# Two attention phases with queries and keys projected transposed and placed by on-chip DMAs, and one exponential in four cast by DVE in phase two

## The chip, the cores and the metric

One core of a Trainium2 chip runs the whole program. The metric is the device time of one execution in microseconds (us). The engines are PE (TensorE, matrix products, with PEld for its weight loads), DVE (VectorE), ACT (ScalarE), POOL (GpSimd) and SP (SyncE, which here only issues DMAs). Each runs its own instructions in order and waits for the others on semaphores.

## What is computed

Eight sequences of 512 tokens, 128 channels, pass four layers. Cut to what matters here:

```
x = x + attn_a(layernorm(x))   # 16 heads of 64, 4 key/value heads, rotary, causal
x = x + moe(layernorm(x))      # 8 experts, top 2
x = x + attn_b(layernorm(x))   # 16 heads of 64 with own keys and values, full, not causal
x = x + moe(layernorm(x))
attn:  q, k, v = x@Wq, x@Wk, x@Wv ; (attn_a: q, k = rope(q), rope(k))
       y = softmax(q k^T / 8) v ;  out = concat(y) @ Wo
```

## The kernel before

The program has four phases: attention a (phase one), experts, attention b (phase two), experts. Numbers are held as pairs of 16-bit values: a high half (the value rounded to f16) and a low half (what the rounding left).

**Steps and slots.** An attention phase works through batches b of 512 tokens, and in each through four steps g of four heads (`GROUP`), so 32 steps a phase. A step has 16 slots: slot u handles unit u, which is one head h = u // 4 and one tile of 128 keys kc = u % 4. In slot u PE writes the scores of unit u+3 (`AHEAD`) and then mixes unit u: probabilities times values (`pe_mix`, 12 small matmuls when nothing is masked). ACT turns the scores into exponentials twice, once in f32 (`pf`) and once in f16 (`ph`), and the difference `pl` = `pf` - `ph` is taken by `dve_low` on DVE or POOL (`pool_tiles` says for which kc). In phase one the masked part is left out, so units have 512, 384, 256 and 128 query columns.

**Work for later steps.** Between the units each slot has a list of tasks, written out by hand in `first_attention` and `second_attention`; every engine walks the same list and does its part. While step st is mixed, values and the row maxima of the next step n are made, and queries and keys of the step after that, n2. `Q0` to `Q3` project queries and keys of one tile of 128 tokens (tokens on the partitions), `V0` to `V3` the values. In phase one DVE multiplies by cosine and sine (`dve_rope`), POOL adds (L689), ACT takes the high half and POOL the low half (L693, L695). In phase two ACT and DVE take the halves straight from PSUM. The result stands in `tmq` and `tmk`, token by token, and `TQ`, `TK`, `TL` and `TT` turn it into `qt`, `kt` and `tt` by PE transposes (`pe_turn`, L233, eight at a time) and an evacuation on DVE (L644) or ACT (L496).

**The maxima.** `mhq` (head h, query tile q) is a product of high halves on PE (`pe_max_scores`, L262) whose row maximum DVE takes (`dve_max`, L610). Two PSUM banks `mx` alternate, so product k waits for maximum k-2. The maximum is written as one more column beside the low halves in `tmq`, so that the transposes TT carry it along and the second score matmul subtracts it.

**Once a batch.** In the steps with g = 0, `WO` projects the heads' outputs of the batch before (`pe_output`, 64 matmuls of f32 in a row, L333) and DVE adds them to x. `LX`, `XH`, `XL`, `TX` normalize and turn the next batch. Seven batches run in a hardware loop, whose branch stands after a step with g = 0. At the start of the program SP issues two DMAs (L1436) that fill the two buffers `slots_in` in HBM for the expert phases, 17,544 KB each.

Of the kernel before, what the change touches and what calls it, by code (L numbers as in the profile page):

```python
# [15 lines left out]
P = 128  # L16
# [11 lines left out]
VW = HD + 2  # L28

# [31 lines left out]
class Attention:  # L61

# [3 lines left out]

    def __init__(self, name, causal, rotary, kv, tasks, evacuated_by, pool_tiles):
        self.name, self.causal, self.rotary, self.kv = name, causal, rotary, kv

        self.queries_keys = (GROUP + kv) * HD
        self.columns = (GROUP + 2 * kv) * HD
        self.tasks = tasks
        self.evacuated_by = evacuated_by  # L80
        self.pool_tiles = pool_tiles
        self.transposed = [x for u in range(UNITS) for x in tasks[u].split() if x in evacuated_by]

    def order(self, task):
        return self.transposed.index(task)

    def evacuations(self, engine, upto):

        return sum(self.evacuated_by[x] == engine for x in self.transposed[:self.order(upto) + 1])

    def lows(self, on_pool, unit):

        return sum((u % NT in self.pool_tiles) == on_pool for u in range(unit + 1))


def first_attention():
    tasks = ["", "V0 TQ01 V1", "TK01 V2", "YT0 V3 m00",
# [1493 lines left out]
```

## Time and profile before

| | us |
|---|---|
| median of 3 runs | 2503.87 (2503.22 to 2504.39) |
| span of the profiled execution | 2507.9 |
| phase one, from its scale factors to those of the experts | 42 to 936 |
| phase two, likewise | 1216 to 2234 |
| a batch in phase one (four batches, 414.17 to 847.29) | 108.3 |
| a batch in phase two (four batches, 1506.22 to 2004.49) | 124.6 |
| busy in that window of phase one: PE, DVE, ACT, POOL | 81%, 75%, 64%, 51% |
| busy in that window of phase two: PE, DVE, ACT, POOL | 90%, 84%, 80%, 31% |

The span is that of the one profiled execution, 4 us above the median of the three timed runs. Matmuls overlap, so a matmul's duration is longer than the time until the next one starts, and PE's busy share is not its share of full work. Where a number matters, the start of one instruction is subtracted from the start of the next.

### The profile page before, as it was taken

To read this page: it belongs to the slowest core of one execution; us is meant where nothing else is said; L and a number is where in the kernel's file an instruction comes from. 1 tells how busy PE (TensorE), PEld (TensorE's weight loads), DVE (VectorE), ACT (ScalarE), POOL (GpSimd) and SP (SyncE) were. 2 spreads that over 40 slices of the span, in tenths; PEclk is the share of its full clock that TensorE was granted. 3 is DMA by queue.
4 is the path that set the end of the run, shared out by engine and by line. 5 is a ranking of instruction groups with operands and counts; after the bars stand their busy time and mean duration, and the time that the engine had idled before them with its cause. 6 is when DMAs were issued, how large, how long until landed. Compare 5 with 4: busy or idle time off the path is not lost.

```text
span 2507.9 us, 70738 instructions
## 1 busy us (share of the span) xinstructions
PE 1893.8 (76%) x23616; PEld 1398.8 (56%) x23617; DVE 1904.9 (76%) x4703; ACT 1606.5 (64%) x3653; POOL 1049.2 (42%) x1219
## 2 busy tenths in 40 slices
PE   1786878887787871397389898989898989961694
PEld 0565656666665661376156666666666666641573
DVE  4875786778777767576788787878787878867676
ACT  2664665667666660376188787878787878850573
POOL 2554455446445436565033232323232323336463
PEclk9998999999999995699699999999999999985897
DMA  9999100000000002222100000000000000003224
GB/s 252 158 158 160 22 3 3 2 3 2 3 2 3 2 2 91 75 80 74 53 2 2 3 2 3 2 3 2 3 2 3 2 2 2 2 26 97 70 80 134
DMA packets 141784, 99.45 MB, mean 40 GB/s; under 512 B 7665, under 2 KB 134897, under 8 KB 141041
## 3 DMA queue, kind: packets, MB, share of 16 engines
q1 hardware_dynamic: 132208, 75.89, 17.2%
q0 software_dynamic: 9216, 18.96, 2.3%
q8 instruction: 202, 3.31, 0.6%
q14 instruction: 158, 1.29, 0.2%
HBM read 29.47 MB, written 56.97 MB: 34 GB/s over the span
## 4 chain that ended last, share of the span: by engine, by line
PE 33%; DVE 26%; issue 18%; POOL 11%; ACT 7%; DMA 3%; DVEq 1%; SPq 0%; POOLq 0%; ACTq 0%
DVE tmq L610 7%; PE pj L333 5%; POOL qr L689 4%; PE tr L233 4%; DVE pl L555 4%; PE mx L262 3%; PE tr L324 2%; PE pv L1049 2%; POOL slots_in L986 2%; ACT tmk L448 2%; POOL tmq L693 2%; DVE turned L644 2%; PE st L284 2%; PE st L285 2%; ACT ph L428 2%
## 5 line engine op out<-in xcount | busy, mean ns | idle before, releaser
L555 POOL TENSOR_TENSOR pl<-pf,ph 128x512 f16<-128x512 f32 (+2 forms) x512 | 495.5, 972 | 1047.1 <-ACT ph L428 1047.1
L427 ACT ACTIVATE pf<-st 128x512 f32<-128x512 f32 (+3 forms) x1024 | 542.9, 530 | 217.7 <-PE st L285 104.6
L610 DVE TENSOR_REDUCE tmq<-mx 128x1 f16<-128x512 f32 (+3 forms) x1024 | 567.9, 585 | 27.7 <-PE mx L265 24.2
L428 ACT ACTIVATE ph<-st 128x512 f16<-128x512 f32 (+3 forms) x1024 | 546.7, 534 | 0.0
L310 PE MATMUL pv<-vb,ph 128*128 128x66 f16 x3328 | 414.6, 194 | 52.9 <-DVE pl L555 26.9
L313 PE MATMUL pv<-vb,ph 128*128 128x64 f16 x3328 | 414.8, 195 | 0.0
L315 PE MATMUL pv<-vb,pl 128*128 128x66 f16 x3328 | 411.7, 193 | 2.0 <-issue 2.0
L310 PEld LDWEIGHTS pv<-vb,ph 128*128 128x128 f16 x3328 | 316.6, 98 | 163.4 <-issue 38.2
L284 PE MATMUL st<-turned,kt 128*128 128x512 f16 (+3 forms) x1024 | 354.6, 346 | 57.1 <-issue 45.6
L262 PE MATMUL mx<-kt,turned 128*128 128x512 f16 (+3 forms) x1024 | 332.9, 343 | 64.9 <-DVE tmq L610 61.6
L555 DVE TENSOR_TENSOR pl<-pf,ph 128x512 f16<-128x512 f32 (+1 forms) x512 | 364.6, 712 | 10.3 <-ACT ph L428 10.0
L285 PE MATMUL st<-turned,kt 128*128 128x512 f16 (+3 forms) x1024 | 354.2, 346 | 0.8 <-issue 0.8
L313 PEld LDWEIGHTS pv<-vb,ph 128*128 128x128 f16 x3328 | 313.6, 98 | 58.9 <-issue 3.3
L315 PEld LDWEIGHTS pv<-vb,pl 128*128 128x128 f16 x3328 | 315.1, 100 | 0.0
L1192 POOL DMA_INDIRECT returned<-y,to x160 | 164.5, 1028 | 129.8 <-DVE y L1156 100.9
L233 PE MATMUL tr<-ident,tmq 128*128 128x128 f16 x2048 | 162.8, 224 | 18.1 <-POOL tmk L695 14.0
L599 DVE SCALAR_TENSOR_TENSOR vb<-pj,vb 128x64 f16<-128x64 f32 (+1 forms) x256 | 82.2, 321 | 120.6 <-ACT vb L433 115.5
L689 POOL TENSOR_TENSOR qr<-rope 128x320 f32<-128x320 f32 x128 | 118.3, 925 | 124.3 <-DVE rope L581 124.2
L986 POOL DMA_INDIRECT slots_in<-kt,slot x128 | 126.3, 987 | 101.5 <-DVE slot L894 65.6
L262 PEld LDWEIGHTS mx<-kt,turned 128*128 128x128 f16 x1024 | 99.2, 97 | 121.0 <-DVE tmq L610 108.2
L284 PEld LDWEIGHTS st<-turned,kt 128*128 128x128 f16 x1024 | 100.7, 98 | 113.3 <-issue 51.4
L241 PE MATMUL tr<-ident,xn 128*128 128x128 f16 x256 | 27.5, 270 | 161.1 <-DVE xn L528 158.3
(188 smaller groups left out, 4612.8 us busy)
## 6 DMA issues: line engine op xcount, KB each, us to landing
slots_in<-xb SPq DMA_DIRECT2D x2, 17544.0 KB, 183.6
xb<-slots_in SPq DMA_DIRECT2D x80, 129.0 KB
kt<-xn SPq DMA_DIRECT2D x32, 256.0 KB
yt<-returned SPq DMA_DIRECT2D x32, 256.0 KB, 4.3
returned<-y,to POOLq DMA_INDIRECT x160
yt<-in_w_dram SPq DMA_DIRECT2D x1, 2048.0 KB, 13.6
kt<-in_w_dram SPq DMA_DIRECT2D x1, 2048.0 KB, 18.1
slots_in<-kt,slot POOLq DMA_INDIRECT x128, 2.4
```

The source lines that it names most:

```text
L233: last = pe.transpose(m.tr16[:, (j * NT + t) * P:(j * NT + t + 1) * P], src, m.ident16[:, :])
L262: last = pe.matmul(m.mx[:, k % 2, 0:keys], m.qt[par][:, h, qt * P:(qt + 1) * P], m.kt[par][:, 0, hk, 0:keys], start=True, stop=not a.causa ...
L284: pe.matmul(out, m.kt[par][:, 0, hk, keys], m.qt[par][:, h, q0:T], start=True, stop=False, skip_group_check=True)
L285: last = pe.matmul(out, m.kt[par][:, 1, hk, keys], m.tt[par][:, h, q0:T], start=False, stop=not a.causal, skip_group_check=True)
L310: pe.matmul(m.pv[:, h % 2, qt, :], m.ph[:, r, q], v[:, kc, hv, 0:VW], start=first, stop=False, skip_group_check=True)
L313: pe.matmul(m.pv[:, h % 2, qt, 0:HD], m.ph[:, r, q], v[:, kc, hv, VW:VW + HD], start=False, stop=False, skip_group_check=True)
L315: last = pe.matmul(m.pv[:, h % 2, qt, :], m.pl[:, r, q], v[:, kc, hv, 0:VW], start=False, stop=(kc == NT - 1), skip_group_check=True)
L427: act.activation(m.pf[:, r, q0:T], m.st[:, u % 2, q0:T], ACT.Exp, scale=HD ** -0.5)
L428: act.activation(m.ph[:, r, q0:T], m.st[:, u % 2, q0:T], ACT.Exp, scale=HD ** -0.5).then_inc(s.exped, 1)
L555: dve.tensor_tensor(m.pl[:, r, q0:T], m.pf[:, r, q0:T], m.ph[:, r, q0:T], ALU.subtract)\
L610: dve.tensor_reduce(m.tmq[n.g % 2][:, qt, h, P:P + 1], m.mx[:, k % 2, 0:(qt + 1) * P if a.causal else T], AX.X, ALU.max).then_inc(s.max_ta ...
L689: pool.tensor_tensor(m.qr[:, t % 2, :, :], m.rope1[:, :, :], m.rope2[:, :, :], ALU.add)\
```

## The change

- **Projections transposed.** Queries and keys are projected with the weights as the stationary operand, so that channels come out on the partitions and all 512 tokens along the row. One projection `P0` to `P4` (phase one) or `P0` to `P3` (phase two) is three 512-column matmuls and covers a pair of heads, or in phase one the pair with its halves swapped for the rotary sum. Weights and rotary tables are laid out for it on the host. The results go to the banks `pj`, `mx` 0 and `mx` 1 in turn.
- **Splitting.** `Hi` takes the high half `eh` on ACT, `Li` the low half `el`: on DVE from PSUM in phase two, on POOL in phase one, behind DVE's products `Ci` (512 columns each) and POOL's sums `Si`.
- **Placing.** SP copies the halves on the chip to where the score matmuls want them: for each head one DMA that writes `eh` twice and one for `el` (`sp_place_queries`), and three for each head's keys (`sp_place_keys`). The transposes TQ, TK, TL, TT and their evacuations go away.
- **Maxima.** They go to `maxes`; `M0`, `M1` turn them with four small matmuls each, ACT copies two rows (`N0`, `N1`) and a DMA places them. The second score matmul has 65 rows instead of 128.
- **Low halves and casts.** In phase one POOL takes kc 0 and 1 and DVE kc 2 and 3 (before: POOL 1 and 3). In phase two POOL takes all 16 of a step (before: 8), and for kc = 3 ACT makes only the f32 exponential; DVE casts it.
- **Values** are projected in one (phase one) or two pieces. **The output projection** is cut into `W0` to `W3` of 16 matmuls in slots 5 to 8.
- **The fill of `slots_in`** is cut into 34 pieces a buffer, one at the top of each step of SP's program in the attention phases.

Core of the diff:

```diff
-    tasks = ["V0", "TQ01 V1 TK01 V2", "YT0 m00 V3", "TQ23 m01",
-             "YT1 m02 m03", "TK23 m10 WO", "TX m11", "m12 TL01 m13 LX Q0",
...
-    return Attention("b", False, False, GROUP, tasks, by, (1, 2))
+    tasks = ["m00 V0", "m01 U0 m02", "m03 Z0 Y0", "m10 K0 V1 m11", "m12 U1 Y1", "m13 Z1 K1 m20 W0",
+             "M0 m21 m22 W1", "N0 m23 TX m30 W2", "m31 XK m32 W3", "m33 WA P0",
+             "H0 P1", "L0 H1 P2 M1", "L1 H2 P3 N1 LX", "L2 H3 XH", "L3 XL", ""]
+    return Attention("b", False, False, GROUP, 4, ["pj", 0, 1, "pj"], 2, tasks, (), (3,), ())
...
+    tasks = ["V0 H2", "L2 m00 U0", "m01 Z0 Y0", "m02 m03 K0", "m10 m11 Y1", "m12 m13 K1 W0",
+             "m20 M0 m21 W1", "m22 N0 m23 TX W2 W3", "XK m30 m31 WA P0", "m32 C0 m33",
+             "S0 P1 P2 LX", "C1 H0 C2 M1 P3", "S1 L0 P4 N1 C3 XH", "H1 C4", "L1 S2 XL", ""]
+    return Attention("a", True, True, 1, 5, ["pj", 0, 1, "pj", 0], 1, tasks, ("H2", "L2"), (), (2, 3))
...
+    pe.matmul(out, w[:, 0, :], m.xt[:, 0, :], start=True, stop=False)
+    pe.matmul(out, w[:, 0, :], m.xt[:, 1, :], start=False, stop=False)
+    pe.matmul(out, w[:, 1, :], m.xt[:, 0, :], start=False, stop=True).then_inc(s.projected, 1)
...
+    if qt == 0:
+        per = 16 * (2 if a.kv == 1 else 5)
+        wait(pe, s.placed[h], n.count(per, per))
...
-    act.activation(m.pf[:, r, q0:T], m.st[:, u % 2, q0:T], ACT.Exp, scale=HD ** -0.5)
-    act.activation(m.ph[:, r, q0:T], m.st[:, u % 2, q0:T], ACT.Exp, scale=HD ** -0.5).then_inc(s.exped, 1)
+    last = act.activation(m.pf[:, r, q0:T], m.st[:, u % 2, q0:T], ACT.Exp, scale=HD ** -0.5)
+    if kc not in a.cast_on_dve:
+        last = act.activation(m.ph[:, r, q0:T], m.st[:, u % 2, q0:T], ACT.Exp, scale=HD ** -0.5)
+    last.then_inc(s.exped, 1)
...
+def sp_place_queries(sp, m, s, x, p, i):
+    par = x.g % 2
+    for j in range(2):
+        h, half = 2 * p + j, slice(j * HD, (j + 1) * HD)
+        sp.dma_start(m.turned[0:HD, :, par, h, :], m.eh[half, i:i + 1, :].to_broadcast([HD, 2, T]))\
+          .then_inc(s.placed[h], 16)
+        sp.dma_start(m.qt[par][HD:P, h, :], m.el[half, i, :]).then_inc(s.placed[h], 16)
...
+def sp_step(sp, m, a, s, g, slots_in, st, main=True, prep=True, queries=True):
...
+    n, n2 = st.next(), st.next().next()
+    zero_piece(sp, m, g, slots_in, st.b * STEPS + st.g + 2)
+    if a.rotary and prep:
...
+        wait(sp, s.split_low, n.count(3, 3))
+        sp_place_queries(sp, m, s, n, 1, 2)
+    if prep:
+        sp_place_rows(sp, m, s, n, 0)
+    if a.rotary and queries:
+        wait(sp, s.split_low, n2.count(3, 1))
+        sp_place_keys(sp, m, a, s, n2, 0, 0)
+    if prep:
+        sp_place_rows(sp, m, s, n, 1)
+    if a.rotary and queries:
+        wait(sp, s.split_low, n2.count(3, 2))
+        sp_place_queries(sp, m, s, n2, 0, 1)
+    elif queries:
+        for p in range(2):
+            wait(sp, s.p_free, n2.count(a.projections, 2 * p + 2))
+            sp_place_queries(sp, m, s, n2, p, 2 * p)
+            sp_place_keys(sp, m, a, s, n2, p, 2 * p + 1)
```

What moves in the programs, at the three places that matter below. SP, before: its whole program from the last loads on to the first expert phase; it issues nothing in phase one.

```order
L1430 DMA b<-in_b_dram 128x32
L1431 DMA bg<-in_bg_dram 128x8
L1432 DMA b<-in_b_dram 128x1024
L1436 DMA slots_in<-xb 128x272x258 x2
L968 DMA kt<-xn 128x4x256 x4
```

SP, now: the first part of one step of phase two, up to the placement of heads 0 and 1 of step n2 (`rows` are the turned maxima).

```order
L723 DMA slots_in<-nothing 128x8x258
L718 DMA turned<-rows 1x2x512 x2
L700 DMA turned<-eh 64x2x512
L702 DMA turned<-el 64x512
L700 DMA turned<-eh 64x2x512
L702 DMA turned<-el 64x512
L711 DMA kt<-eh 64x512
L712 DMA kt<-eh 64x512
L713 DMA kt<-el 64x512
L711 DMA kt<-eh 64x512
L712 DMA kt<-eh 64x512
L713 DMA kt<-el 64x512
```

The row DMAs of the maxima stand ahead of ten placements, and the seventh of the ten is the last that head 0 waits for; ten more follow for heads 2 and 3.

PE, before: phase two, the tasks of slot 1 (`tmq` and `tmk` hold the halves token by token).

```order
L58 REGISTER_ALU
L233 MATMUL tr<-ident,tmq 128x128 x8
L191 MATMUL pj<-wb,xt 128x256
L192 MATMUL pj<-wb,xt 128x256
L193 MATMUL pj<-wb,xt 128x256
L58 REGISTER_ALU
L233 MATMUL tr<-ident,tmk 128x128 x8
```

PE, now: phase two, the tasks of slot 0, which follow the mix of unit 0.

```order
L60 REGISTER_ALU x2
L249 MATMUL mx<-kt,turned 128x512
L60 REGISTER_ALU
L219 MATMUL pj<-wb,xt 128x256
L220 MATMUL pj<-wb,xt 128x256
L221 MATMUL pj<-wb,xt 128x256
```

The transposes are gone, and the first product for the maxima (L249, `m00`) has moved up to slot 0; it is the instruction that waits for the placements of head 0.

DVE, before: phase two, the end of slot 7 and the first half of slot 8 (L590 and L592 split a tile of queries and keys).

```order
L590 SCALAR_TENSOR_TENSOR tmq<-pj,tmq 128x4x64
L592 SCALAR_TENSOR_TENSOR tmk<-pj,tmk 128x4x64
L565 RECIPROCAL rs<-pv 128x4
L58 REGISTER_ALU
L567 TENSOR_TENSOR y<-pv,rs 128x4x64
L58 REGISTER_ALU
L610 TENSOR_REDUCE tmq<-mx 128x1
L58 REGISTER_ALU
L555 TENSOR_TENSOR pl<-pf,ph 128x512
```

DVE, now: phase two, from the last maximum (slot 9) to slot 12.

```order
L593 TENSOR_REDUCE maxes<-mx 128x1
L60 REGISTER_ALU
L572 SCALAR_TENSOR_TENSOR el<-pj,eh 128x512
L60 REGISTER_ALU
L547 RECIPROCAL rs<-pv 128x4
L60 REGISTER_ALU
L549 TENSOR_TENSOR y<-pv,rs 128x4x64
L60 REGISTER_ALU
L572 SCALAR_TENSOR_TENSOR el<-mx,eh 128x512
```

All sixteen maxima are now taken by slot 9, no low half `pl` stands on DVE, and the second split (L1, the last row) is what lets SP place heads 0 and 1.

## Rows read from the trace of the kernel before

**Rows 1.** The page: the span, and part 1, each engine's busy time.
```profile
span 2507.9 us, 70738 instructions
...
PE 1893.8 (76%) x23616; PEld 1398.8 (56%) x23617; DVE 1904.9 (76%) x4703; ACT 1606.5 (64%) x3653; POOL 1049.2 (42%) x1219
```

**Rows 2.** Windows of four batches each, phase one and phase two.
```profile
core 0: us, PE busy (x) PEld busy (x) DVE busy (x) ACT busy (x) POOL busy (x), PEclk, DMA share, GB/s
414.17:847.29 433.12, 352.75 (x4641) 274.01 (x4641) 324.52 (x798) 278.32 (x773) 222.98 (x320) 0.96 0.01 3
...
1506.22:2004.49 498.27, 449.75 (x5667) 312.98 (x5666) 417.35 (x829) 400.56 (x789) 153.83 (x128) 0.98 0.01 2
```

**Rows 3.** Chain that ended last: start us, us, what (x64 is the output projection).
```profile
207.20 8.94 issue
...
414.17 7.35 PE pj L333 x64
...
434.61 2.36 issue
...
847.29 7.35 PE pj L333 x64
...
1506.22 7.14 PE pj L333 x64
...
1779.25 2.60 issue
...
2004.49 7.14 PE pj L333 x64
```

**Rows 4.** Timeline inside phase two: start us, us, engine, line, operation.
```profile
1602.06 0.61 PE L233 MATMUL tr<-ident,tmk 128*128 128x128 f16 x8
...
1602.51 0.38 PE L262 MATMUL mx<-kt,turned 128*128 128x512 f16 x1
...
1602.72 0.38 PE L284 MATMUL st<-turned,kt 128*128 128x512 f16 x1
...
1603.15 0.19 PE L310 MATMUL pv<-vb,ph 128*128 128x66 f16 x1
...
1603.52 0.38 PE L262 MATMUL mx<-kt,turned 128*128 128x512 f16 x1
...
1604.36 0.60 ACT L427 ACTIVATE pf<-st 128x512 f32<-128x512 f32 x1
...
1604.86 0.59 ACT L428 ACTIVATE ph<-st 128x512 f16<-128x512 f32 x1
...
1604.89 1.88 DVE L610 TENSOR_REDUCE tmq<-mx 128x1 f16<-128x512 f32 x3
```

**Rows 5.** Groups by line and form in the window of phase two.
```profile
L610 DVE TENSOR_REDUCE tmq<-mx 128x1 f16<-128x512 f32 x256 | 167.7, 685 | 0.7
...
L555 POOL TENSOR_TENSOR pl<-pf,ph 128x512 f16<-128x512 f32 x128 | 153.8, 1210 | 344.4 <-ACT ph L428 344.4
...
L555 DVE TENSOR_TENSOR pl<-pf,ph 128x512 f16<-128x512 f32 x129 | 100.7, 781 | 0.0
```

**Rows 6.** Groups by line and form in the window of phase one.
```profile
L689 POOL TENSOR_TENSOR qr<-rope 128x320 f32<-128x320 f32 x64 | 59.7, 933 | 38.0 <-DVE rope L581 38.0
...
L578 DVE TENSOR_TENSOR rope<-pj,cos 128x320 f32<-128x320 f32 x64 | 31.0, 484 | 5.7 <-POOL qr L689 4.4 <-issue 1.4
```

**Rows 7.** Chain around the first block load of the expert phase.
```profile
1038.99 2.10 DMA xb<-slots_in
```

**Rows 8.** SyncE's issues of that load: ns minimum, median, maximum.
```profile
L1009 SPq DMA_DIRECT2D xb<-slots_in x80: 372/373/415, 1039.0 to 2455.1; - x80
```

**Rows 9.** DMA issues: KB each, median us to landing.
```profile
yt<-returned SPq DMA_DIRECT2D x32, 256.0 KB, 4.3
```

**Rows 10.** SyncE's timeline at the start: start us, us.
```profile
20.34 119.25 SPq L1436 DMA_DIRECT2D slots_in<-xb  x2
```

**Rows 11.** Window during the loading of the weights; last column GB/s.
```profile
10.00:20.00 10.00, 0.00 (x0) 0.00 (x0) 2.33 (x2) 4.25 (x2) 0.00 (x0) 1.00 1.03 426
```

More of the change, by code:

```diff
@@ L28 @@
 VW = HD + 2
+MAXES = 32
+WEIGHTS = 5
 class Step:
@@ L79, in __init__ @@
         self.tasks = tasks
[L80 to L93, printed above, removed]
@@ L214, in pe_turn @@
[L214 to L234 removed]
+        self.late = late
@@ new lines, in __init__, with casts, lows, bank_before @@
+        self.cast_on_dve, self.low_on_dve = cast_on_dve, low_on_dve
+        self.splits = 3 if rotary else 4
+    def casts(self, unit):
+        return sum(u % NT in self.cast_on_dve for u in range(unit + 1))
+    def lows(self, on_dve, unit):
+        return sum((u % NT in self.low_on_dve) == on_dve for u in range(unit + 1))
+    def bank_before(self, i):
+        same = [k for k in range(i) if self.banks[k] == self.banks[i]]
+        return same[-1] if same else None
+    def last_in(self, bank):
+        return max(k for k in range(self.projections) if self.banks[k] == bank)
@@ new lines, in every_step, with bank @@
+def every_step(eng, step, ends):
+    step(Step(-1, STEPS - 2), main=False, prep=False)
+    step(Step(-1, STEPS - 1), main=False)
+    step(Step(0, 0))
+    with eng.Fori(0, B - 1) as b:
+        for g in range(1, STEPS):
+            step(Step(b, g))
+        step(Step(b + 1, 0))
+    for g in range(1, STEPS):
+        step(Step(B - 1, g), prep=(g < STEPS - 1), queries=(g < STEPS - 2))
+    ends(Step(B - 1, STEPS - 1))
+def bank(m, where):
+    return m.pj[:, :] if where == "pj" else m.mx[:, where, :]
@@ new lines, in pe_values @@
+def pe_values(pe, m, a, s, n, i):
+    if i == 0:
+        wait(pe, s.p_free, n.count(a.projections, a.last_in("pj") + 1))
+    else:
+        wait(pe, s.v_free, n.count(a.values, i))
+    wide, tiles = a.kv * HD, NT // a.values
+    w = m.w[a.name][:, :, n.g, a.projections * P:a.columns]
+    for k in range(tiles):
+        tile = slice((i * tiles + k) * P, (i * tiles + k + 1) * P)
+        out = m.pj[:, k * wide:(k + 1) * wide]
+        pe.matmul(out, m.xt[:, 0, tile], w[:, 0, :], start=True, stop=False)
+        pe.matmul(out, m.xt[:, 1, tile], w[:, 0, :], start=False, stop=False)
+        last = pe.matmul(out, m.xt[:, 0, tile], w[:, 1, :], start=False, stop=True)
+    last.then_inc(s.v_projected, 1)
@@ L267, in pe_max_scores, with pe_turn_max @@
     last.then_inc(s.max_scored, 1)
+def pe_turn_max(pe, m, a, s, st, n, p, main):
+    wait(pe, s.max_taken, n.count(UNITS, UNITS // 2 * (p + 1)))
+    if p == 0 and main and not st.is_first():
+        wait(pe, s.y_kept, st.previous().count(2, 2))
+    elif p == 0:
+        wait(pe, s.max_kept, n.count(2, 0))
+    elif main and st.g == 2 and not st.is_last_batch():
+        wait(pe, s.x_kept, st.b + 2)
+    else:
+        wait(pe, s.max_kept, n.count(2, 1))
+    for t in range(NT):
+        last = pe.matmul(m.tr32[0:MAXES, t * P:(t + 1) * P], m.maxes[:, p, t, :], m.ident16[:, :],
+                         start=True, stop=True)
+    last.then_inc(s.max_turned, 1)
 def pe_scores(pe, m, a, s, st, u):
@@ L408, in ends @@
     def ends(last):
+        wait(pe, s.v_free, last.count(a.values, a.values))
+        wait(pe, s.max_kept, last.count(2, 2))
         for p in range(2):
@@ L705, with attention_sp @@
+def attention_sp(sp, m, a, s, g, slots_in):
+    every_step(sp, lambda st, **k: sp_step(sp, m, a, s, g, slots_in, st, **k), lambda last: None)
 EXPERTS, HIDDEN, TOP = 8, 512, 2
```

542 lines of the change are left out of this document (255 added, 287 removed), and 3 rows, old and new, of the table tasks.

## The prediction

> **What bounds the kernel now.** I read the page first: no engine is busy for more than 76% of the span [rows 1], so the reader should look for the phase in which one is, and for what stands between the engines. The windows of four batches come next [rows 2]. A batch takes 433.12/4 = 108.3 us in phase one and 498.27/4 = 124.6 us in phase two. Phase two is the tight one: PE, DVE and ACT are busy for 90%, 84% and 80%, POOL for 31%. In phase one all four leave room (81, 75, 64 and 51%), so there it is the order of dependent pieces that sets the time. The chain that ended last then shows two things that occur once a batch: the output projection, 7.35 us in phase one and 7.14 us in phase two during which PE serves nobody else, and an "issue" of 2.36 and 2.60 us at the loop's branch [rows 3]. Without them a step takes (108.3 - 7.35 - 2.36)/4 = 24.6 us in phase one and (124.6 - 7.14 - 2.60)/4 = 28.7 us in phase two.
>
> What PE would need without any wait comes from starts in the timeline [rows 4]: a 512-column matmul every 0.21 us (I use 0.215), twelve mixing matmuls in 0.37 us, eight transposes in 0.45 us. A step of phase two is 32 score matmuls (6.9), 16 for the maxima (3.4), 16 mixes (5.9), projections (2.6 + 1.3), eight groups of eight transposes (3.6) and the turning of y (0.9), together 24.6 us. So 4.1 us of the 28.7 are waits, with DVE and ACT nearly as full.
>
> **Phase two, step by step.** Removed on PE: 3.6 us of transposes. Added: eight small matmuls, as one group at most 0.45. Projections keep their columns (12 x 512 and 12 x 256). PE's bare need falls to 21.4 us. DVE loses eight low halves of 781 ns and five evacuations of 1,024 columns, which I price like a 512-column maximum, 685 ns [rows 5]. It gains four casts, for which no row exists: between nothing and the 781 ns of a subtraction of the same size; I take 0.4. A maximum starts every 0.6 us [rows 4]. DVE then needs some 18 us, and the price of the cast moves nothing. ACT's exponentials start 0.50 us apart [rows 4]; with 28 of them and ten copies of 0.6 us it needs about 20 us. POOL takes 16 low halves at 1,210 ns [rows 5], 19.4 us, three slots ahead of use. PE stays the fullest, and the in-order walk sets the rest. I walk it, with 0.8 us a slot for two scores and a mix, 0.65 us a projection, 1.05 us for two exponentials, 0.6 us for a copy.
>
> *Slots 9 to 0*, clock at PE's start of slot 9. P0 ends at 1.7, ACT does H0 by 4.0 behind two units, L0 by 4.8, P1 ends 3.1, H1 5.6, L1 6.4. PE enters slot 12 at 4.8 and slot 13 at 6.25. ACT in slot 12 has one exponential, H2 and N1, and ends at 7.3. Only then SP can issue the rows of the maxima, which stand ahead of the placements. One issue costs SP 0.37 us [rows 8], I take 0.4: the rows and seven placements start within 2.8 us after 7.4, so the last one that head 0 needs starts at 10.2. The nearest row for issue to landing is 2.10 us, for 129 KB [rows 7]; these have 64 or 128 KB. It lands at 12.3 to 12.6. PE, held by ACT (exponentials of units 16 and 17), is at m00 at 10.65. **So m00 stalls by about 2 us in each step**; slot 1 begins at 13.4.
>
> *Slots 1 to 8.* No transposes; PE and DVE alternate on the maxima, two a slot, 0.65 us each on DVE. By the same walk slot 1 ends at 1.2, slot 3 at 4.8, slot 5 at 7.5, slot 7 at 11.0 and slot 8 at 12.5. A step is 13.4 + 12.5 = 25.9 us against 28.7: -2.8. The four pieces W0 to W3 still take PE's 7.1 us, but fill some 0.8 us of waits a batch: -0.2 a step. 32 steps: **-96 us**.
>
> **Phase one.** PE's transposes fall from 40 to 8 small ones (-1.8 us) while projections go from 4,608 to 8,448 columns (+1.6 us at 0.215 for 512): nothing. DVE's products are 512 columns wide; 320 cost 484 ns [rows 6], so six of about 0.69 replace eight of 0.48. POOL's sum of 320 columns costs 933 ns [rows 6]; for 512 I take 1.3 us, bounds 0.93 and 1.5. The chain is P2, C2, S1, H1, L1 and a placement, where L1 stands behind the low half of unit 17 on POOL. Walking as above from slot 8: C0 delays the last maximum and with it P2, which ends at 5.9; S1 ends 8.0, H1 10.4, unit 17's low half 12.2, L1 13.4; two placements land at 16.2. PE stands at m00 from 13.0: **3.2 us of stall**. Slots 1 to 7 take another 7.7 us, and DVE's lag adds 0.45: 24.4 against 24.6. With the cut output projection -0.2 more, 32 steps: **-14 us**.
>
> **Once only.** The fill of `slots_in` took SP 119.25 us for two issues [rows 10] and kept the DMA engines busy through the first batches. The one "issue" at the loop's branch in that time is 8.94 us instead of 2.36 [rows 3]: **-6 us**. The weights and tables are 0.9 MB larger, at 426 GB/s [rows 11]: **+2 us**.
>
> **What the new DMAs do to the branch.** They land beside SP's piece of the fill at the top of each step, and the branch stands right there. A piece is 1/34 of a buffer, 119.25/68 = 1.75 us of issue. How much of the 6.6 us extra at the branch [rows 3] returns is unknown: bounds 0 and 6.6 us at 14 branches (0 to 92). I take 1 us, nearest to the quiet case because the engines have pauses: **+14 us**. Stalls at m00 may lower the granted clock, which is 0.96 and 0.98 in the windows [rows 2]: **+4 us**, bounds 0 and 30.
>
> **Sum.** -96 - 14 - 6 + 2 + 14 + 4 = -96 us. Against the profiled execution's 2507.9 us span this gives 2412; that execution stands 4 us above the median of the runs, 2503.9, so I predict 2408.
>
> The Trainium skill ("DMA: Bandwidth & Descriptors", Anatomy of one DMA) puts one DMA at about 2.0 us fixed plus its bytes at 436 GB/s, for another issuing path. For 128 KB that is an estimate of 2.3 us where the row of 129 KB shows 2.10; by the page both stalls would be 0.2 us longer, 64 x 0.2 = 13 us in all, 2421.
>
> **Rivals.**
> - *The placements land late, and the kernel is slower.* Each step waits on a pile of 64-row DMAs. The forecast has 96 us to lose over 64 steps: it decides when head 0's last DMA lands 1.5 us later than assumed, 3.6 us after its issue. For it: a 256 KB load takes 4.3 us [rows 9], and 16 engines also get the pieces of the fill. Against: these are 64 to 128 KB, and 129 KB took 2.10. At 4.3 us it is 64 x 2.2 = 141 us more: 2549. Chance 0.12.
> - *The placements are hidden.* If ACT or PE reach m00 later than my walk says, the stall was not there to pay and the step is shorter than my sum of both. Half of both stalls gone is 32 x (1.0 + 1.6) = 83 us: 2325. Chance 0.17.
> - *The branch or the clock costs its bound.* 92 + 30 instead of 18: 2512 at most, half of it 2460. Chance 0.08.
> - *POOL becomes the bound.* In phase two 19.4 us of 25.9, in phase one 4 x 2.2 + 3 x 1.3 + 3 x 1.2 = 16.3 of 24.4, but bunched in slots 9 to 14, where it is the chain. At 1.5 us a sum and a split held up by one more low half, 1.5 us a step in phase one: 2456. Chance 0.10.
> - *The forecast*, 2350 to 2445: chance 0.53.
>
> **How the numbers follow.** 0.2% of this kernel, 5 us, is what a measurement can tell from no change. The late placements and the worst of the branch reach above 2509: slower 0.12; within 5 us 0.02; faster 0.86. The range reaches from the hidden placements, 2315, to the branch and POOL cases, 2475; outside lie most of the late case and the far end of the hidden one.
>
> **What would show it.** PE's wait at the first product of the maxima (L249) on a DMA: about 2 us in each step of phase two and 3 us in phase one. A batch of phase two at 113 us and of phase one at 107 us. No L233 rows; POOL near 60% busy in phase two's window with no PE wait on it; the "issue" at the branch at 3 to 4 us. I am wrong if issue to landing of the placements is above 3.6 us, if PE's wait in phase one names POOL's sum or split rather than the DMA, or if a batch of phase two stays above 120 us.

## The result and the profile after

| | before | now |
|---|---|---|
| median, us | 2504.13 (2503.22 to 2507.34, 4 runs) | 2655.28 (2643.47 to 2662.9, 4 runs) |
| ratio | 1 | 1.0591, 95% interval 1.0563 to 1.062 |
| phase one, us | 894.1 | 980.2 |
| phase two, us | 1018.3 | 1082.9 |
| the two expert phases, us | 279.9 and 273.5 | 279.9 and 274.6 |

The change makes the kernel 5.9% slower. Forecast were 96 us less; measured are 151 us more, outside the range. Phase one lost 86 us and phase two 65, and nothing moved elsewhere. (A phase runs from the start of ACT's scale factors, `std`, to that of the next.)

The page of the changed kernel, against [rows 1]:

```profile
span 2661.1 us, 65284 instructions
...
PE 1913.7 (72%) x20896; PEld 1318.5 (50%) x20897; DVE 1624.4 (61%) x3967; ACT 1381.1 (52%) x3045; POOL 1385.7 (52%) x1280
```

Windows of four batches, phase one and phase two, columns as in [rows 2]:

```profile
442.06:926.76 484.70, 366.76 (x4176) 262.78 (x4176) 301.96 (x669) 249.31 (x644) 249.41 (x225) 0.89 0.20 52
...
1476.94:2009.35 532.41, 443.67 (x4769) 283.76 (x4769) 299.44 (x589) 316.06 (x612) 292.95 (x257) 0.88 0.26 65
```

A batch takes 121.2 us in phase one (before 108.3, forecast 107) and 133.1 in phase two (before 124.6, forecast 113). DVE's and ACT's work has shrunk as forecast and POOL is far from full, so no engine became the bound. The granted clock (the share of TensorE's full speed that it was given, the column behind POOL's) says more: 0.89 and 0.88 where it was 0.96 and 0.98. Of the 65 us that phase two lost, the waits of its window tell the first part. The columns: engine, line and releaser, then us in total, times, longest us.

```profile
PE mx L249 <- DMA kt<-el: 44.3, 16, 3.8
PE st L285 <- issue: 15.7, 4, 4.1
...
ACT pf L397 <- PE st L286: 216.4, 160, 6.1
...
POOL pl L537 <- DVE ph L525: 145.5, 64, 6.3
...
SPq L718 <- ACT rows L429: 274.1, 32, 12.2
```

PE waits at m00 (L249) for a placement in each of the 16 steps, 2.8 us on average, and everybody behind it waits in turn. SP itself waits for the rows of the maxima (L718), with the placements queued behind them. In phase one the same wait stands in 12 of 16 steps, 2.9 us each:

```profile
PE mx L249 <- DMA turned<-el: 35.1, 12, 3.1
PE mx L204 <- DVE maxes L593: 19.0, 16, 1.2
```

Here is one such stall from close by. SyncE's timeline in phase two, from the row of the maxima to the seventh placement, the last that head 0 needs (start us, us, instruction):

```profile
1694.12 0.61 SPq L718 DMA_DIRECT2D turned<-rows  x1
1694.89 0.67 SPq L700 DMA_DIRECT2D turned<-eh  x1
1695.61 0.79 SPq L702 DMA_DIRECT2D turned<-el  x1
1696.44 0.61 SPq L700 DMA_DIRECT2D turned<-eh  x1
1697.09 0.60 SPq L702 DMA_DIRECT2D turned<-el  x1
1697.74 0.60 SPq L711 DMA_DIRECT2D kt<-eh  x1
1698.38 0.60 SPq L712 DMA_DIRECT2D kt<-eh  x1
1699.02 0.60 SPq L713 DMA_DIRECT2D kt<-el  x1
```

PE's timeline at the same place; the bracket is the idle time before and its releaser:

```profile
1696.61 0.39 PE L285 MATMUL st<-turned,kt 128*128 128x512 f16 x1 [0.50 <-ACT ph L399]
1696.83 0.38 PE L286 MATMUL st<-turned,kt 65*128 65x512 f16 x1
...
1697.39 0.19 PE L314 MATMUL pv<-vb,pl 128*128 128x66 f16 x1
1701.07 0.61 PE L249 MATMUL mx<-kt,turned 128*128 128x512 f16 x1 [3.48 <-DMA kt<-el]
...
1702.75 0.63 PE L285 MATMUL st<-turned,kt 128*128 128x512 f16 x1
1703.17 0.63 PE L286 MATMUL st<-turned,kt 65*128 65x512 f16 x1
...
1706.94 0.38 PE L285 MATMUL st<-turned,kt 128*128 128x512 f16 x1
1707.15 0.38 PE L286 MATMUL st<-turned,kt 65*128 65x512 f16 x1
```

Three things are to be read here. The seventh placement starts 4.90 us after the row DMA, not 2.8, because SP takes 0.64 us from one issue to the next, and 0.72 to 0.83 us for the first three. (Over the 31 such stretches of phase two it is 4.6 to 6.0 us, 4.95 on average.) It lands 2.05 us later, as forecast. And behind the stall the same pair of score matmuls starts 0.42 us apart where it started 0.22 apart before: PE went from the higher level of its clock (2.4 GHz) to the lower (1.2 GHz) in the 3.5 us that it stood, and its work behind the stall takes twice as long, until by 1706.94 the starts are 0.21 us apart again.

The rows of single instructions: SyncE's issue of the heads' keys, queries and rows (ns minimum, median, maximum), and the median us from issue to landing:

```profile
L713 SPq DMA_DIRECT2D kt<-el x160: 588/597/749, 57.3 to 2334.8; - x160
...
L700 SPq DMA_DIRECT2D turned<-eh x256: 606/617/1942, 57.9 to 2329.9; - x128
...
L718 SPq DMA_DIRECT2D turned<-rows x128: 581/634/733, 68.2 to 2349.7; - x128
...
L723 SPq DMA_DIRECT2D slots_in<-nothing x68: 388/409/3035, 21.8 to 2350.3; - x68
...
turned<-eh SPq DMA_DIRECT2D x256, 128.0 KB, 2.4
kt<-eh SPq DMA_DIRECT2D x320, 64.0 KB, 2.0
turned<-el SPq DMA_DIRECT2D x256, 64.0 KB, 2.1
```

The groups whose price had been estimated: POOL's low half and DVE's cast in phase two, POOL's sum in phase one.

```profile
L537 POOL TENSOR_TENSOR pl<-pf,ph 128x512 f16<-128x512 f32 x257 | 294.1, 1157 | 239.5 <-DVE ph L525 145.5 <-ACT ph L399 94.0
...
L525 DVE CAST ph<-pf 128x512 f16<-128x512 f32 x64 | 26.7, 418 | 1.5 <-ACT pf L397 1.5
...
L655 POOL TENSOR_TENSOR rope<-rope 128x512 f32<-128x512 f32 x32 | 41.7, 1304 | 14.6 <-DVE rope L567 14.6
```

**PE's time, split.** To see what the slow clock takes I went through the starts of all matmuls in each window. The usual gap behind a matmul of a line and width is its bare need; a gap up to about twice that counts the excess as slow clock, a longer one as idle. Us per batch:

| | bare | slow clock | idle | batch |
|---|---|---|---|---|
| phase one before | 75.2 | 4.8 | 28.3 | 108.3 |
| phase one now | 75.2 | 9.9 | 35.8 | 121.2 |
| phase two before | 104.2 | 4.4 | 15.9 | 124.6 |
| phase two now | 92.3 | 14.3 | 26.5 | 133.1 |

(The split leaves up to 0.3 us a batch unplaced, and some short waits of PE count as slow. The granted clock bounds it: 0.88 over 133.1 us means 32 us a batch at the lower level, which is half the higher, so PE can lose at most 16 us there, and the split has 14.3; for phase one the bound is 13 us and the split has 9.9.) The change took 11.9 us a batch off PE in phase two and nothing off it in phase one, both as forecast. It then gave back more in idle time and slow clock: in eight batches of each phase 8 x (5.1 + 9.9) = 120 us more of slow clock, and 8 x (7.5 + 10.6) = 145 us more idle, against 8 x 11.9 = 95 us less work. (That makes 170 where the phases lost 151: four batches stand for all eight. Drawing the line between slow and idle elsewhere moves the 120 to between 110 and 140 us.)

### The profile page after: what moved, and what is told of

Its sections match the earlier page's. It is cut to its first block, busy times and chain, and to the rows that moved or that the text cites. A ratio compares the mean times of both kernels' runs of the same rounds, so it can differ in the third digit from the quotient of the medians.

```text
span 2661.1 us, 65284 instructions
## 1 busy us (share of the span) xinstructions
PE 1913.7 (72%) x20896; PEld 1318.5 (50%) x20897; DVE 1624.4 (61%) x3967; ACT 1381.1 (52%) x3045; POOL 1385.7 (52%) x1280
## 4 chain that ended last, share of the span: by engine, by line
PE 43%; issue 18%; POOL 11%; DVE 11%; SPq 6%; DMA 6%; ACT 4%; DVEq 1%; POOLq 0%; ACTq 0%
PE mx L249 6%; PE pj L331 4%; PE st L285 4%; POOL pl L537 4%; PE st L286 4%; DVE maxes L593 3%; DMA kt<-el 3%; POOL el L662 2%; PE pv L1101 2%; POOL slots_in L1038 2%; PE pv L314 2%; PE pv L309 2%; PE pv L312 2%; POOL rope L655 2%; PE tr L322 2%
## 5 line engine op out<-in xcount | busy, mean ns | idle before, releaser
L537 POOL TENSOR_TENSOR pl<-pf,ph 128x512 f16<-128x512 f32 (+1 forms) x768 | 849.0, 1117 | 925.8 <-ACT ph L399 647.5
L593 DVE TENSOR_REDUCE maxes<-mx 128x1 f16<-128x512 f32 (+3 forms) x1024 | 577.9, 589 | 604.8 <-PE mx L249 334.4
L249 PE MATMUL mx<-kt,turned 128*128 128x512 f16 (+3 forms) x1024 | 360.3, 383 | 192.5 <-DMA kt<-el 94.5
L399 ACT ACTIVATE ph<-st 128x512 f16<-128x512 f32 (+3 forms) x896 | 455.7, 509 | 0.0
L285 PE MATMUL st<-turned,kt 128*128 128x512 f16 (+3 forms) x1024 | 376.6, 368 | 95.5 <-ACT ph L399 50.2
L314 PE MATMUL pv<-vb,pl 128*128 128x66 f16 x3328 | 429.9, 198 | 16.8 <-issue 16.8
L286 PE MATMUL st<-turned,kt 65*128 65x512 f16 (+3 forms) x1024 | 376.9, 368 | 0.0
L312 PEld LDWEIGHTS pv<-vb,ph 128*128 128x128 f16 x3328 | 326.3, 101 | 67.6 <-issue 15.9
L314 PEld LDWEIGHTS pv<-vb,pl 128*128 128x128 f16 x3328 | 324.0, 102 | 17.8 <-issue 17.8
L249 PEld LDWEIGHTS mx<-kt,turned 128*128 128x128 f16 x1024 | 99.9, 103 | 255.2 <-DMA kt<-el 84.2
L537 DVE TENSOR_TENSOR pl<-pf,ph 128x256 f16<-128x256 f32 (+1 forms) x256 | 121.7, 476 | 63.9 <-ACT ph L399 63.9
L655 POOL TENSOR_TENSOR rope<-rope 128x512 f32<-128x512 f32 (+1 forms) x96 | 123.8, 1289 | 53.9 <-DVE rope L567 27.9
L286 PEld LDWEIGHTS st<-turned,kt 65*128 65x128 f16 x1024 | 107.0, 104 | 52.8 <-issue 7.8
L1101 PE MATMUL pv<-w,turned 128*128 x640 | 114.3, 273 | 18.7 <-issue 15.2
```

The costliest lines, as they stand in the source:

```text
L249: last = pe.matmul(m.mx[:, k % 2, 0:keys], m.qt[par][:, h, qt * P:(qt + 1) * P], m.kt[par][:, 0, hk, 0:keys], start=True, stop=not a.causa ...
L285: pe.matmul(out, m.kt[par][:, 0, hk, keys], m.qt[par][:, h, q0:T], start=True, stop=False, skip_group_check=True)
L286: last = pe.matmul(out, m.kt[par][0:HD + 1, 1, hk, keys], m.tt[par][0:HD + 1, h, q0:T], start=False, stop=not a.causal, skip_group_check=True)
L312: pe.matmul(m.pv[:, h % 2, qt, 0:HD], m.ph[:, r, q], v[:, kc, hv, VW:VW + HD], start=False, stop=False, skip_group_check=True)
L314: last = pe.matmul(m.pv[:, h % 2, qt, :], m.pl[:, r, q], v[:, kc, hv, 0:VW], start=False, stop=(kc == NT - 1), skip_group_check=True)
L399: last = act.activation(m.ph[:, r, q0:T], m.st[:, u % 2, q0:T], ACT.Exp, scale=HD ** -0.5)
```

## The experiments

All ratios are to the kernel before, timed on the same chip. The first theory is that the stall at m00 is what went wrong, and that the clock multiplies it. The rivals are the casts and the cut fill, which the change also brought.

**SP's order in phase two.** The rows of the second pair no longer stand ahead of the placements, and head 0's five copies go before head 1's.

```diff
-    if prep:
+    if a.rotary and prep:
         sp_place_rows(sp, m, s, n, 1)
...
-            sp_place_queries(sp, m, s, n2, p, 2 * p)
-            sp_place_keys(sp, m, a, s, n2, p, 2 * p + 1)
+            if queries:
...
+                for j in range(2):
+                    sp_place_queries(sp, m, s, n2, p, 2 * p, (j,))
+                    sp_place_keys(sp, m, a, s, n2, p, 2 * p + 1, (j,))
+            if prep and p == 0:
+                sp_place_rows(sp, m, s, n, 1)
```

> The changed kernel, but in phase two SP places heads 0 and 1 before the rows of the second pair of maxima, and all five copies of head 0 before those of head 1; nothing else is changed. Theory P (the placement chain SP-DMA-m00 is what makes phase two slow): the last copy that m00 waits for is issued some 3 us earlier (one row issue and two placements of 0.64 us each fewer ahead of it, and no wait for N1, about 1.1 us). The stall at m00 of 3.5 us falls below 1 us, PE keeps its clock, and a step of phase two loses 2.5 to 4 us: 80 to 130 us, a ratio of 0.95 to 0.97 to the changed kernel. Phase one stays. Rival Q (PE's stall only covers for an exponential or low half that is late as well): the wait moves to the scores or the mix behind it, and less than 30 us are won.

Measured: 2510.21 us (2508.6 to 2513.01), ratio 1.0031 (1.0019 to 1.0044). That is 145 us faster than the changed kernel and more than I had expected. Only phase two moved, from 1082.9 to 935.8 us, which is 82.5 less than before the change. Its window and PE's wait at m00:

```profile
1560.70:2016.82 456.12, 408.17 (x4768) 267.83 (x4768) 300.34 (x589) 314.89 (x612) 292.37 (x257) 0.98 0.30 76
...
PE mx L249 <- DMA kt<-el: 7.8, 10, 1.5
```

A batch takes 114.0 us and the clock is at 0.98 again. The engines do the same work as in the changed kernel: SP's order alone made the loss of phase two, and hid a gain behind it.

**The two halves of that edit.** First only the rows go behind, then only the heads are put in order.

```diff
 rows only:
-    if prep:
+    if a.rotary and prep:
         sp_place_rows(sp, m, s, n, 1)
...
             sp_place_keys(sp, m, a, s, n2, p, 2 * p + 1)
+            if prep and p == 0:
+                sp_place_rows(sp, m, s, n, 1)
...
 heads only:
+                for j in range(2):
+                    sp_place_queries(sp, m, s, n2, p, 2 * p, (j,))
+                    sp_place_keys(sp, m, a, s, n2, p, 2 * p + 1, (j,))
```

> One half of the order of phase two: the rows of the second pair of maxima are issued behind the placements of heads 0 and 1, while head 0 and head 1 are still mixed in their order. In the changed kernel the second split is ready at 1693.0 us and the first placement is issued at 1694.9, so the stall at m00 (3.5 us) should shrink by 1.9 us. If a stall costs its own length, the kernel is 32 x 1.9 = 60 us faster than the changed one. If the granted clock is what multiplies it, and the shorter stall of 1.6 us no longer brings the clock down, it is up to 110 us faster, and the sum of this run and of heads only differs from the 145 us that both together gave.

> The other half: the rows stay ahead, but all five copies of head 0 go before those of head 1, so that head 0 waits for the fifth instead of the seventh: 2 x 0.64 = 1.3 us less stall, 2.2 us left. If a stall costs its own length: 41 us faster than the changed kernel. If the clock still falls behind a stall of 2.2 us, no more than that; if not, up to 90.

Measured: rows only 2562.21 us (2559.8 to 2563.25), ratio 1.0237 (1.0213 to 1.0262), 93 us faster than the changed kernel; heads only 2585.77 (2581.28 to 2589.08), 1.0328 (1.0301 to 1.0355), 70 us faster. Each gives more than the 60 and 41 us that were expected if a stall costs its own length; by the table below the stalls got 6.3 and 5.5 us a batch shorter, 50 and 44 us in eight batches. The parts add up to 163 us where both together gave 145, and so do the shorter stalls: 11.8 us a batch against 9.1. Windows of five batches and the wait, rows only:

```profile
1458.09:2055.34 597.25, 519.91 (x5961) 339.29 (x5961) 373.38 (x736) 393.82 (x765) 365.86 (x321) 0.96 0.29 73
...
PE mx L249 <- DMA kt<-el: 23.8, 16, 2.6
```

And heads only:

```profile
1462.79:2077.14 614.35, 533.05 (x5960) 345.04 (x5960) 373.84 (x736) 394.55 (x765) 365.92 (x321) 0.94 0.28 70
...
PE mx L249 <- DMA kt<-el: 28.1, 15, 2.6
```

With the changed kernel this gives four points of one curve, per batch of phase two:

| | stall at m00, us | clock | batch, us |
|---|---|---|---|
| both | 2.0 | 0.98 | 114.0 |
| rows only | 4.8 | 0.96 | 119.4 |
| heads only | 5.6 | 0.94 | 122.9 |
| changed kernel | 11.1 | 0.88 | 133.1 |

From end to end 9.1 us more of stall cost 19.1 us: 2.1 us for each.

**Dummy matmuls during the wait.** Twelve 512-column matmuls on data that is there, ahead of m00's wait, keep PE busy while the placements are as late as in the changed kernel. This separates the clock from the wait.

```diff
+    if k == 0:
+        for _ in range(12):
+            pe.matmul(m.mx[:, 0, :], m.ident16[:, :], m.w["b"][:, 0, 0, 0:T], start=True, stop=True,
+                      skip_group_check=True)
     if k == 0 and a.kv == 1:
         wait(pe, s.keys_placed, n.count(3 * 16, 3 * 16))
```

> The changed kernel with twelve extra matmuls of 512 columns, 2.6 us, on PE ahead of the wait for the placements in each step of both phases; their result is overwritten by m00. Theory C (the stalls cost twice, once as wait and once as the half clock that the trace shows for 6.8 to 10.2 us after most of them): the granted clock in the windows of four batches rises from 0.89 and 0.88 to 0.95 or more, and the kernel gets faster by 50 to 120 us although PE does more. Rival (the clock only falls while PE has nothing to do anyway, and nothing behind it is bound by PE): no change or some us slower.

Measured: 2562.97 us (2561.1 to 2567.8), ratio 1.0248 (1.0231 to 1.0265), 92 us faster than the changed kernel although PE does 12 x 64 matmuls more. Its windows of phase one and two:

```profile
430.04:894.62 464.58, 382.86 (x4369) 259.89 (x4369) 301.89 (x669) 248.39 (x644) 249.57 (x225) 0.97 0.21 54
1555.11:2052.91 497.80, 449.08 (x4960) 283.56 (x4961) 298.46 (x589) 314.34 (x612) 292.50 (x257) 0.98 0.28 70
```

In phase two the batch falls from 133.1 to 124.4 us: 8.7 us is the clock, net of what the dummies cost where they outlast the wait. The 10.4 us from there to the 114.0 of the right order is the wait itself. By the split of PE's time slow clock falls from 14.3 to 5.8 us. In phase one the batch falls by 5.1 us; half of that is another effect (the shifted program, below).

**The cast back on ACT.**

```diff
-    return Attention("b", False, False, GROUP, 4, ["pj", 0, 1, "pj"], 2, tasks, (), (3,), ())
+    return Attention("b", False, False, GROUP, 4, ["pj", 0, 1, "pj"], 2, tasks, (), (), ())
```

> The changed kernel, but ACT makes the f16 exponential of kc = 3 itself again, as before the change, and DVE casts nothing. Theory P: ACT waits for scores for over 200 us in four batches of phase two, so the four exponentials of 0.5 us a step disappear in its waits: ratio 0.995 to 1.005. Rival (the cast is what the change gains by or loses by): over 1% either way; slower if ACT is close to the path, faster if DVE's cast delays POOL, which waits for it 145 us in four batches.

Measured: 2658.4 us (2655.23 to 2660.61), ratio 1.0626 (1.0608 to 1.0644); a batch of phase two takes 133.1 us, as in the changed kernel. The cast on DVE costs and gives nothing here: both engines had room. Whether it does in the order without the stall, where less slack is left, was not run.

**The fill in two DMAs at the start again.** The pieces go away; `slots_in` is zeroed ahead of the phases, in SP's queue, with the changed kernel's source `nothing`.

```diff
-    zero_piece(sp, m, g, slots_in, st.b * STEPS + st.g + 2)
...
+            for s in experts:
+                sp.dma_start(s.slots_in.rearrange("(j p) c -> p j c", p=P),
+                             m.nothing[:, 0:1, :].to_broadcast([P, SLOTS // P, ROW])).then_inc(g.zeroed, 16)
```

> The changed kernel with the two fills of slots_in issued at the start as before, instead of 68 pieces among the steps. Theory P: the pieces cost little, 0.4 us of SP's time a step where SP waits anyway; without them the branch's pause may get shorter, but the first batches lie beside the full transfer again and their placements land late, so 0 to 20 us slower in all, and the batches of the later windows change by less than 1 us. Rival (the pieces on the DMA engines are what delays the placements or the fetch of instructions): the batches of the later windows get over 3 us shorter, 40 us or more in all.

Measured: 2848.0 us (2843.17 to 2851.36), ratio 1.1374 (1.1356 to 1.1393). I had not seen what is queued behind: SyncE's timeline at the start, and PE's longest wait.

```profile
24.93 111.72 SPq L1490 DMA_DIRECT2D slots_in<-nothing  x1
136.69 111.94 SPq L711 DMA_DIRECT2D kt<-eh  x1
248.67 0.72 SPq L712 DMA_DIRECT2D kt<-eh  x1
...
PE mx L249 <- DMA turned<-el: 277.4, 26, 201.0
```

The first placement stands behind 35 MB of fill, and PE waits for it for 201 us, which accounts for the 193 us more than in the changed kernel. The later batches (122.0 and 132.2 us) change by less than 1 us and the stops behind the branch stay (3.2 to 3.9 us). So the pieces cost the path at most 1 us a batch, and from this queue placements are possible only because the fill had been cut. Before, SP issued nothing in phase one and its queue could stay full.

**The same for phase one.** To SP's new order in phase two comes: H1 and L1 moved up to slot 12, and heads 0 and 1 placed ahead of the second pair's rows.

```diff
-             "S0 P1 P2 LX", "C1 H0 C2 M1 P3", "S1 L0 P4 N1 C3 XH", "H1 C4", "L1 S2 XL", ""]
+             "S0 P1 P2 LX", "C1 H0 C2 M1 P3", "S1 L0 P4 N1 H1 L1 C3 XH", "C4", "S2 XL", ""]
...
     if a.rotary and queries:
         wait(sp, s.split_low, n2.count(3, 2))
         sp_place_queries(sp, m, s, n2, 0, 1)
+    if a.rotary and prep:
+        sp_place_rows(sp, m, s, n, 1)
```

> The kernel with SP's new order in phase two (e1_sp_order), and now phase one too: H1 and L1, the split of heads 0 and 1, stand in slot 12 instead of 13 and 14, so on POOL ahead of the low halves of units 16 and 17, and SP places heads 0 and 1 ahead of the second row copy. Theory P (in phase one as well m00 waits for a chain that is only badly ordered): the placement is issued 2.5 to 3 us earlier, the wait of 2.9 us at m00 mostly goes, the granted clock of the window of phase one rises from 0.89 to 0.94 or more, and phase one (980 us) gets 80 to 120 us shorter: 2390 to 2430 us in all. Rival L (POOL is the bound there: the low halves that stand behind L1 now come late, and PE waits for them in the mix): under 30 us.

Measured: 2457.66 us (2449.2 to 2459.85), ratio 0.9838 (0.9814 to 0.9862): faster than the kernel before, but short of what I expected. Phase one goes from 976.7 to 922.8 us, its batch from 120.1 to 113.4. The stall is nearly gone, the batch is not where the forecast had it with a stall of 3.2 us a step:

```profile
418.31:871.95 453.64, 356.16 (x4176) 251.51 (x4177) 318.72 (x669) 246.94 (x644) 251.60 (x225) 0.93 0.22 56
...
PE pv L309 <- DVE pl L537: 7.7, 4, 1.9
PE mx L249 <- DMA turned<-el: 5.8, 9, 1.3
...
PE pv L309 <- POOL pl L537: 4.7, 8, 0.8
```

So the first theory holds, and a part of the rival with it: PE now waits 12.4 us in four batches for low halves in the mix, where it was 1.9 us in the changed kernel. How much the earlier split and how much SP's order gave was not separated.

**Dummy matmuls on top of it**, six in phase one and three in phase two.

> e5_phase1 with extra matmuls ahead of the wait for the placements, six in a step of phase one and three in phase two (512 columns, overwritten by m00). Theory C+P: where the stall is gone there is little left to keep warm; 0 to 15 us either way against e5_phase1. If half clock is still frequent in e5_phase1 for the short stalls that are left, 20 us or more faster.

Measured: 2468.79 us (2464.84 to 2472.97), ratio 0.9874 (0.9847 to 0.9902), 11 us slower. The clock of phase one rises only from 0.93 to 0.95 and that of phase two does not rise (0.97 for 0.98): with the stall gone they save little and cost their own time.

**The output projection in one piece** (with SP's new order in phase two, phase one as changed).

```diff
-             "m20 M0 m21 W1", "m22 N0 m23 TX W2 W3", "XK m30 m31 WA P0", "m32 C0 m33",
+             "m20 M0 m21", "m22 N0 m23 TX", "XK m30 m31 WA P0", "m32 C0 m33",
```

(W0 to W3 all stand in slot 5 then, and likewise in phase two.)

> e1_sp_order with the output projection in one piece again, 64 matmuls in a row in slot 5, in both phases. The prediction gave the cut 0.2 us a step, 13 us in all: 5 to 20 us slower than e1_sp_order. Rival (the cut is the gain, since the other engines starve for 7 us otherwise): 40 us or more slower. Rival (it does nothing, as DVE and ACT have slack): within 3 us.

Measured: 2528.85 us (2525.8 to 2529.82), ratio 1.0118 (1.0092 to 1.0143). Against 1.0031 that is 0.9%, 22 us; the profiled spans are 17 us apart. The forecast had 13 us for this step (0.2 us in each of 64).

**The last maximum ahead of C0.** In phase one P2 waits for the bank that m33's maximum frees, 1.2 us in each step.

```diff
-"m32 C0 m33"
+"m32 m33 C0"
```

> e5_phase1 with the last maximum m33 ahead of the rotary products C0 in slot 9 of phase one. The trace of the changed kernel shows PE waiting 1.2 us a step at P2 for that maximum. If P2 and with it C2, S1, H1, L1 are on the path, up to 1.2 us a step, 38 us in all, are won; but C0, S0 and P3 come 0.7 us later. Theory P: 10 to 30 us faster than e5_phase1. Rival (after e5_phase1 the chain has slack, or S0 in front of S1 on POOL eats the gain): within 5 us.

Measured: 2444.74 us (2441.88 to 2447.04), ratio 0.9782 (0.9757 to 0.9808), 13 us faster by the medians. The profiled phase one is only 9 us shorter, though 1.2 us in 32 steps would be 38. The wait for the maximum is gone, but PE waits more for ACT's exponentials (23.9 us in four batches for 15.2) and 5.0 us for DVE's products, and the clock is at 0.91 for 0.93.

**The program shifted.** In phase one PE stops once a batch, in the middle of a mix, for nothing that the trace shows. As a stop of every batch this is new with the change. The changed kernel's two waits of that kind, whole run:

```profile
PE st L285 <- issue: 44.0, 12, 4.1
...
PE pv L314 <- issue: 16.8, 6, 3.0
```

Six small matmuls in each step of phase one shift what lies behind them in PE's program.

```diff
+    if k == 0 and a.rotary:
+        for _ in range(6):
+            pe.matmul(m.mx[:, 0, 0:64], m.ident16[:, :], m.w["b"][:, 0, 0, 0:64], start=True, stop=True,
+                      skip_group_check=True)
```

> The best version so far (2445 us in another run) with six 64-column matmuls ahead of m00 in phase one only, which shift PE's program. They cost 6 x 0.03 = 0.2 us a step, 6 us in all. PE stops once a batch for 2.7 to 3.0 us in the middle of a mix (wait for nothing, 16.8 us in six executions) in every version whose PE program has the changed kernel's length, and not in the two with dummy matmuls. If that stop hangs on where the instructions lie, it goes away: 11 us faster than the best version. If it was the clock or the placements that took it away there, it stays: 6 us slower.

Measured: 2433.09 us (2426.44 to 2441.96), ratio 0.9736 (0.9706 to 0.9765), by the ratios 12 us faster than the version above. The row of L314 is gone, phase one falls from 913.9 to 896.0 us. The clock (0.93 for 0.91) and the wait for placements (5.5 us in four batches for 4.7) are nearly as they were, so the stop goes with PE's program and not with these. That the place of the instructions decides, rather than the running of six more, is the likelier reading and was not separated.

**The second split one slot later.** H1 and L1 stand in slot 13, the rest as shifted.

```diff
-"S1 L0 P4 N1 H1 L1 C3 XH", "C4"
+"S1 L0 P4 N1 C3 XH", "H1 L1 C4"
```

> As the shifted version, but the second split of phase one (H1, L1) stands in slot 13 instead of 12. ACT waits there for POOL's sum (52.9 us in four batches), and PE for ACT's exponentials right behind. If this wait is what keeps phase one at 112.5 us a batch, the later place gives up to 13 us a batch back, at most 100 us; if the placements are what counts, they come about 1.2 us later, m00 stalls by 2.4 instead of 1.2 us in each step, and with the clock it is 30 to 60 us slower than the shifted version.

Measured: 2422.19 us (2418.36 to 2446.89), ratio 0.9708 (0.9648 to 0.9768). The runs overlap with those of the shifted version, and phase one is the same (898.1 us). Neither expectation held. PE waits longer for the placement, and less for ACT's exponentials, which is no gain: 4.3 us a batch more at m00 cost nothing here, so the 2.1 us for each us is the price of phase two alone. Waits of PE in four batches, first shifted:

```profile
PE st L289 <- ACT ph L403: 24.7, 28, 2.1
...
PE mx L253 <- DMA turned<-el: 5.5, 9, 1.2
```

Then with the later split:

```profile
PE mx L253 <- DMA turned<-el: 22.6, 20, 2.1
PE st L289 <- ACT ph L403: 14.5, 28, 0.7
```

This version is the fastest that I ran: 2.9% faster than the kernel before, with phase one at 898.1 us (before 894.1) and phase two at 927.3 (before 1018.3).

## Why the prediction was wrong

**What failed first: the clock.** "Stalls at m00 may lower the granted clock", the prediction says, and puts that at +4 us, bounds 0 and 30. By the split of PE's time slow clock costs 120 us more than before over both phases, and the dummy matmuls win 92 us net back, some 17 of them by the shift. The stall had been forecast at 2 and 3.2 us in 64 steps, and I priced each at its length. The curve above shows 2.1 us for each us. The Trainium skill ("TensorE: Matmul & The Clock Gate", HAM oscillation — how this bites in real kernels) tells of just this: a wait for a DMA in every tile of work can bring the slow clock back every time, so that its price is paid again in each. The trace agrees: 0.42 us between the starts of 512-column matmuls behind the stall shown, 0.22 ahead of it, and a granted clock of 0.88 over four batches with one such stall in every step. Even with SP as quick as assumed the forecast would have missed: the rows-only version stalls less (1.2 us a step) than the 2 us of my walk and takes 119.4 us a batch, not 113.

**What failed second: SP's issues.** "I take 0.4" from the row of a load from HBM [rows 8]. A copy on the chip takes SP 0.60 to 0.63 us, and at least 0.64 from one to the next, at each of the three sizes: 64 x 512, twice that, or two rows of 2 KB in all. From the row DMA to the start of the seventh placement it was 4.90 us in place of 2.8. PE was ready 3.47 us behind the row DMA (my walk: 3.25) and the landing took 2.05 us (2.10): both of these terms held. The stall of that step was 3.5 us, 2.8 on average, for the 2 forecast. The Trainium skill ("Perfetto Trace Analysis", What "DMA-bound" means) counts the issuing engine's track among the things that can bound a kernel, when it is solid with issues; SP's track is solid from 1694 to 1708 us in the step shown, while the DMA share of the window is 0.26.

**The rival with the right sign** was late placements, at 0.12, and it had the wrong mechanism: it decided at a landing of 3.6 us, and the landings took 2.0 to 2.4 by their medians. The condition that told was the other one that I named: a batch of phase two above 120 us. I should have given SP's order a rival of its own, for ten issues behind one wait stood in the rows of the program.

**Phase two, the rest.** The sum of -96 us for its steps is nearly what the right order gives (-82.5 for the whole phase). PE's bare need fell by 11.9 us a batch, forecast 4 x 3.15 = 12.6. The batch was 114.0 for 113. That is partly luck: the walk had 2 us of stall in each step and no slow clock, that version has 0.5 us of stall and 5.7 us a batch of slow clock.

**Phase one.** The stall is nearly what I forecast, 2.9 us in three of four steps for 3.2, and PE's bare need did not move, as I had it. The idle time is right too: in a step, without the output projection and the stops at and behind the branch, PE idles (35.8 - 6.4)/4 = 7.4 us; the walk's 24.2 us less a bare need of 17.0 make 7.2. What the walk lacked is the slow clock, 9.9/4 = 2.5 us a step, of which the step before already had 1.2. I compared a walk at full clock with a measured step. With the second stop (2.8 us a batch) this makes up nearly all of the 14 us by which the batch missed. The three edits of phase one (placements and split earlier, m33, the shift) took 977 down to 896 us, 2 us above before; so in none of the orders tried does the change gain anything in phase one, where PE's bare need did not fall. The forecast of -14 us had no source but the walk (and the rounded figures printed there, 32 x 0.4, make 12.8).

**Small terms.** The branch: PE's stop there grew by 0.5 to 0.6 us, forecast 1; the second stop of 2.8 us was not foreseen, 17 us in all. The piece of 8.94 us at one branch [rows 3] is gone with the whole fill; the longest stop is now 4.1 us (-6: about right). The weights moved the start of phase one from 42.0 to 43.5 us (+2: right). Casts at nothing: right. POOL's sum at 1.3: 1.304 measured, the cast at 0.4: 0.418. POOL is busy for 55% of phase two's window, and PE never waits for it there. The cut output projection is worth 17 to 22 us, forecast 13 by its 0.2 us in 64 steps.

**Open.** Why the mean clock in phase one stays at 0.91 to 0.94 when the stalls are short; and what decides the place of the second stop. A version with the placements issued from two engines was not tried.

## What to carry to other kernels

When work moves from a busy engine to a queue of DMAs, count the issues in a row behind the last wait ahead of them, price each by a row of the same kind (on the chip, from HBM), and put first what is needed first: here the order of ten issues was worth 145 us of 2655. Price a repeated stall of TensorE not at its length but with the slower matmuls behind it, 2.1 us for each us in phase two, and never set a walk at full clock against a measured step: split the measured one first into bare need, slow clock and idle time. And where an engine's bare need does not fall, as in phase one, distrust a sum that finds a gain.

## What the runs showed of the hardware

- SyncE needs 0.60 to 0.63 us to issue a DMA from one place on the chip to another, for 2 KB as for 128 KB; 0.37 for a load of 129 KB from HBM [rows 8] and 0.41 for a store of 516 KB to it. The landings take 2.0 to 2.4 us.
- A DMA issued behind a fill of 35 MB on the same queue waits for it: its issue, at 136.69 us, was held for 111.94 us, and PE's wait for the placements ended at 255 us.
- Within a stall of 3.5 us TensorE's clock fell to the lower level; a mean stall of 1.2 us a step (2.6 at most) still left the window at 0.96 instead of 0.98.
- PE stops a second time, for 2.2 to 3.1 us, once a batch of phase one at one place some 3 us behind its stop at the loop's branch, in every version with the same length of PE's program and in none of the four in which dummy matmuls make it longer. The Trainium skill ("Runtime: NRT & Kernel Launch", Instruction fetch mechanics) says that a taken branch can make the sequencer fetch its program anew before it goes on. The 3.3 to 4.1 us at the branch in the changed kernel agree with that; that the second stop is such a fetch too, no run here shows.
